# The score bias of the last cross-attention item: from VectorE adds to TensorE matmuls with ScalarE copies, and a new order

## The chip, the core and the metric

One NeuronCore of one Trainium2 chip runs the whole program. The metric is the device time of one execution in microseconds (us). PE is TensorE (PEld its weight loads), DVE is VectorE, ACT is ScalarE, POOL is GpSimd, SP is SyncE. SBUF is the on-chip memory, and PSUM the eight accumulation banks that PE writes and that DVE and ACT read.

## The reference, cut to what matters

The input x has 4 batches of 512 rows by 128. Four blocks follow one another, each added to x. Only the third and the fourth bear on the change:

```python
x = x + L0_xattn(layernorm(x), ctx, ctx)          # 16 heads of 8, 77 keys
x = x + L0_ffn(layernorm(x))                      # 2 layers: local attention + gated feed-forward
x = x + L1_xattn(layernorm(x), ctx, ctx, bias, w_out)
x = x + L1_ffn(layernorm(x))                      # two matmuls on int8-like values, gelu between

# L1_xattn
logits  = einsum('bhqd,bhkd->bhqk', q, k) + bias  # bias: 16 x 512 x 77, the same for all batches
weights = softmax(logits / sqrt(8))
out     = einsum('bhqk,bhkd->bhqd', weights, v) @ w_out
```

## The kernel before

Every engine runs one long list of instructions in a fixed order. The work is cut into items: A0 to A3 (first cross-attention, one per batch), eight blocks (batch, layer) of local attention and feed-forward, and C0 to C3 (second cross-attention). The last item, C3, is the one that the change touches.

For each engine a string in the table `ORDER` says in which order the streams of work take turns: X is the first half of a cross item (normalise, scores, exponentials), V its second half (transposes of the probabilities, times the values, output projection), Z and W the last feed-forward of an item (W is the second half of C3), P, T, U and F the local attention and feed-forward, K filler matmuls on constants that compute nothing. "X5 V3" means five steps of X and then three of V. A second string, `BANK_TURNS`, says which of the eight PSUM banks each result takes. Engines wait for one another through semaphores only, and within an engine nothing overtakes.

One tile of a C item (128 rows, 16 heads of 77 keys, 1232 columns) goes this way:

- PE: four score matmuls (L704), one per group of four heads, each 32 rows deep and 308 columns wide, into four banks. A step of X on PE is two of them, a half tile. PE works FP32 in two passes, so the trace counts two records per matmul.
- DVE: four adds (L1252), each reading a bank and the bias tile `bias_t` (`score_bias` in the code) and writing 308 columns of `probs`; then one maximum over the tile (L1267).
- POOL: adds the negative maximum (L605).
- ACT: the exponential (L1003), and thereby `probs` is ready for V.
- PE: ten transposes (L756); ACT copies them out in three pieces (L1022, `probsT`); PE: 34 small matmul records with the values (L771); ACT copies the result out (L1030, `o_raw`).

After the tiles of an item, `o_raw` is turned back (L727), divided by its sums on DVE (L1300, L1301), turned again (L737), copied by ACT (L1013), projected (L748) and added to x on DVE (L1277). Then the Z stream of that item starts: statistics (L1145 to L1153), inverse roots on POOL (L585), integers on DVE (L1159 to L1184), transposes (L806), a copy on ACT (L1046), matmuls (L812), DVE (L1338), gelu and square on ACT (L1050, L1052), maxima (L1343), integers (L1166, L1169), transposes (L818), copies (L1056), matmuls (L826), the last add (L1361), store. Exp and gelu need different tables on ACT, and a table load stands at each change. The Z stream of C2 runs between the X and V work of C3.

`probs` has two buffers, so tile t+2 may be written only when the transposes of tile t are done.

## Time and profile before

| | us |
|---|---|
| runs of the kernel before | 568.08, 570.77, 570.9 (median 570.77) |
| the profiled execution | 568.24 |
| its span, first to last instruction | 566.3 |
| outside the span | 1.94 |
| PE busy | 511.6 (90%) |
| ACT busy | 442.7 (78%) |
| DVE busy | 430.8 (76%) |
| POOL busy | 390.1 (69%) |

The shares are means over stages with different limits: PE is busy in nearly all of the stretch from 40 to 470 us and much less after it. In the rows further down the first number is the start in us from the first instruction, the second the duration. Granted clock is that of PE, 1.00 being 2.4 GHz and 0.50 being 1.2 GHz.

### The profile page before, as it was taken

How to read it: one execution, taken by the hardware profiler on the slowest of the kernel's cores; microseconds unless marked ns; L12 is line 12 of the kernel's file. 1: busy time of each engine (PE TensorE's matmuls, PEld its weight loads, DVE VectorE, ACT ScalarE, POOL GpSimd, SP SyncE). 2: the span in 40 equal slices, each digit the busy share in tenths (PEclk: the TensorE clock that was granted, in tenths of full speed). 3: DMA queues.
4: the chain of work that ended last, by engine and by line, in shares of the span. 5: the costliest groups of instructions: out<-in, count | busy, mean ns of one | idle time of the engine just before them, and what ended most of it. 6: DMA issues, size and time to landing. Idle time of an engine off the chain costs nothing.

```text
span 566.3 us, 15006 instructions
## 1 busy us (share of the span) xinstructions
PE 511.6 (90%) x5639; PEld 369.0 (65%) x5644; DVE 430.8 (76%) x1070; ACT 442.7 (78%) x1174; POOL 390.1 (69%) x239
## 2 busy tenths in 40 slices
PE   6979999999999999999999999999999997877722
PEld 4557576786678677677667758757866784644602
DVE  3879999878786675774746888666886889788787
ACT  3366787989978899988699898798789967935823
POOL 2001579898999989988879899999869265324221
PEclk9999999999999999999999999999999999986955
DMA  8900011001100210200110200020002000000000
GB/s 295 423 8 10 16 38 27 22 3 39 29 2 2 52 47 2 66 2 2 32 37 1 67 1 3 20 59 22 3 19 60 21 21 2 1 19 1 2 19 20
DMA packets 12952, 21.47 MB, mean 38 GB/s; under 512 B 1488, under 2 KB 7504, under 8 KB 12752
## 3 DMA queue, kind: packets, MB, share of 16 engines
q1 hardware_dynamic: 12448, 20.25, 12.0%
q8 instruction: 46, 0.75, 0.6%
q10 hardware_dynamic: 432, 0.25, 0.2%
q14 instruction: 26, 0.21, 0.1%
HBM read 12.11 MB, written 1.05 MB: 23 GB/s over the span
## 4 chain that ended last, share of the span: by engine, by line
PE 73%; ACT 15%; DVE 7%; issue 3%; POOL 1%; DMA 1%; ACTq 0%; DVEq 0%; POOLq 0%
PE ps L843 10%; PE ps L937 6%; PE ps L901 6%; PE ps L912 5%; PE ps L756 5%; PE ps L890 5%; PE ps L771 5%; PE ps L704 5%; PE ps L871 4%; PE ps L856 4%; PE ps L883 4%; PE ps L944 3%; PE ps L716 2%; ACT probsT L1022 2%; PE ps L865 2%
## 5 line engine op out<-in xcount | busy, mean ns | idle before, releaser
L626 POOL TENSOR_TENSOR inv_norm<-guarded,minus_half 128x16 f32<-128x16 f32 x32 | 93.2, 2913 | 4.2 <-DVE guarded L1400 4.2
L1089 ACT ACTIVATE probs_l<-ps,neg_max_l 128x128 f32<-128x128 f32 x256 | 90.7, 389 | 6.2 <-DVE neg_max_l L1407 6.0
L630 POOL TENSOR_TENSOR rot_a<-rot_a,rot_b 128x1024 f32<-128x1024 f32 x32 | 75.7, 2364 | 0.0
L642 POOL TENSOR_TENSOR probs_l<-probs_l,row_sum_l 128x1024 f32<-128x1024 f32 x32 | 60.6, 1896 | 19.7 <-DVE row_sum_l L1415 19.6
L843 PE MATMUL ps<-w_qkv,hT_l 128*128 128x512 f32 x128 | 65.5, 606 | 0.0
L1391 DVE TENSOR_TENSOR rot_a<-ps,rot 128x512 f32<-128x512 f32 x64 | 43.8, 685 | 28.4 <-ACT squares L1072 27.4
L635 POOL TENSOR_TENSOR rot_a<-rot_a,inv_norm 128x1024 f32<-128x1024 f32 x32 | 60.9, 1902 | 2.2
L1089 ACT ACTIVATION_READ_ACCUMULATOR probs_l<-ps,neg_max_l 128x1 f32 x256 | 58.6, 229 | 0.0
L1407 DVE TENSOR_REDUCE neg_max_l<-ps 128x4 f32<-128x512 f32 x64 | 42.1, 683 | 21.0 <-PE ps L871 20.8
L1022 ACT ACTIVATE probsT<-ps 128x512 f32<-128x512 f32 (+1 forms) x96 | 46.7, 539 | 14.5 <-PE ps L756 14.3
L756 PE MATMUL ps<-ident,probs 128*128 128x128 f32 x320 | 49.4, 295 | 8.5 <-ACT probs L1003 8.5
L585 POOL TENSOR_TENSOR root_Z<-spread_Z,minus_half 128x4 f32<-128x4 f32 (+1 forms) x19 | 17.4, 914 | 54.3 <-DVE spread_Z L1153 34.4
L756 PEld LDWEIGHTS ps<-ident,probs 128*128 128x128 f32 x320 | 39.9, 152 | 20.9 <-ACT probs L1003 10.5
L1003 ACT ACTIVATE probs<-probs 128x1232 f32<-128x1232 f32 x32 | 39.6, 1240 | 16.8 <-POOL probs L605 8.8
L1072 ACT ACTIVATE squares<-ps 128x512 f32<-128x512 f32 x64 | 39.2, 622 | 13.1 <-PE ps L843 8.2
L937 PE MATMUL ps<-hT_f,layer_w 128*128 128x512 f32 x96 | 46.8, 603 | 2.3 <-ACT hT_f L1119 2.2
L605 POOL TENSOR_TENSOR probs<-probs,neg_max 128x1232 f32<-128x1232 f32 x16 | 36.0, 2248 | 17.1 <-DVE neg_max L1267 17.1
L771 PE MATMUL ps<-probsT,v_flat 128*32 128x128 f32 x1088 | 41.7, 280 | 6.2 <-ACT probsT L1022 5.2
L771 PEld LDWEIGHTS ps<-probsT,v_flat 128*32 128x32 f32 x1088 | 33.1, 111 | 18.7 <-issue 16.0
L1392 DVE TENSOR_TENSOR rot_b<-ps,rot 128x512 f32<-128x512 f32 x64 | 43.6, 681 | 0.0
L704 PE MATMUL ps<-k_diag,hT 32*128 32x308 f32 x256 | 39.9, 518 | 2.8 <-ACT hT L994 1.4
L901 PEld LDWEIGHTS ps<-probsT_l,v_win 128*64 128x64 f32 x1024 | 32.5, 138 | 12.1 <-issue 10.4
(162 smaller groups left out, 1249.6 us busy)
## 6 DMA issues: line engine op xcount, KB each, us to landing
v_win<-v_win SPq DMA_DIRECT2D x56, 128.0 KB, 2.3
bias_t<-score_bias SPq DMA_DIRECT2D x1, 2464.0 KB, 17.0
layer_w<-layer SPq DMA_DIRECT2D x2, 900.0 KB, 10.7
w_qkv<-wqkv SPq DMA_DIRECT2D x2, 768.0 KB, 9.9
v_flat<-value_tables SPq DMA_DIRECT2D x4, 272.0 KB, 3.0
x_res<-x SPq DMA_DIRECT2D x4, 256.0 KB, 7.5
probs_l<-rot SPq DMA_DIRECT2D x1, 768.0 KB, 7.5
out<-x_res SPq DMA_DIRECT2D x3, 256.0 KB, 2.2
```

The lines of the kernel that those rows point to most:

```text
L626: g.tensor_tensor(inv_norm[:, t], guarded[:, t], minus_half, ALU.pow).then_inc(norms_inverted.sem, 1)
L630: g.tensor_tensor(rot_a[:, t], rot_a[:, t], rot_b[:, t % 2], ALU.add).then_inc(rot_added.sem, 1)
L635: g.tensor_tensor(qk, qk, inv_norm[:, t].unsqueeze(2).to_broadcast([P, 2 * LH, LD]), ALU.mult).then_inc(qk_ready.sem, 1)
L642: g.tensor_tensor(w, w, row_sum_l[:, t].unsqueeze(2).to_broadcast([P, LH, P]), ALU.mult).then_inc(probs_ready.sem, 1)
L704: mm(to[:, 0:GK].rearrange("p (h k) -> p h k", h=GH), hT[rows, tile(t)], k_diag[rows, n], start=True, stop=True, tile_position=(32 * grp, ...
L756: last = tr(to[:, tile(c - a)], probs[:, t % 2, tile(c)], ident)
L771: last = mm(to[strip:strip + 32, tile(region)], v_flat[:, s, PAIRS.index((grp, c))], probsT[:, tile(c)], start=(c == GROUP_CHUNKS[grp][0]) ...
L843: mm(to, hl[:, tile(t)], wqkv[:, l, k * INNER:(k + 1) * INNER], start=True, stop=True).then_inc(ps.fill(it, "QK", t, k), 1)
L901: last = mm(to[heads, c * P + j * WIN:c * P + (j + 1) * WIN], v_win[:, 2 * t + j, at:at + LD], probsT_l[:, half, c * P + j * WIN:c * P + ( ...
L937: mm(to, w1[l][:, (1 - k) * HC + c], hT_f, start=True, stop=True).then_inc(ps.fill(it, "F", c, k), 1)
L1022: a(probsT[:, first * P:end * P], ps.bank(it, "PT", t, n)[:, 0:(end - first) * P], ACT.Copy).then_inc(ps.empty(it, "PT", t, n), 1)
L1089: last = a(probs_l[:, t % 2, tile(hd)], ps.bank(it, "S", t, half)[:, tile(c)], ACT.Exp, bias=neg_max_l[:, t, hd:hd + 1], accum_out=row_sum ...
```

## The change

For C3 alone, the add of the bias moves. PE adds it: behind the two score matmuls of a half tile, which now stay open, PE multiplies the identity by the bias tile into the same two banks (`start=False`), 128 rows deep and 308 columns wide each, 16 such matmuls in all. ACT then copies each bank to `probs` (16 copies of 308 columns), and the 16 adds on DVE are gone; the maximum, POOL's add and the exponential stay. The other C items keep the adds on DVE.

The filler matmuls go from four steps to two, and `ORDER` and `BANK_TURNS` are laid anew from the first turn to the last.

```diff
+PE_BIAS = CROSS[-1:]
...
-WARM = [Warm(CROSS[0], 0, 4)]
+WARM = [Warm(CROSS[0], 0, 2)]
...
     "tensor":
-        "X1 V1 X1 Z1 X1 Z1 X1 K1 X1 K1 X4 K2 V3 X1 V4 X1 V4 X1 V6 X2 V1 X1 V1 X2 V1 X2 V4 X1 V4 X2 V1 P1 V1 X1 V2 P2 V2 "
+        "X1 V1 X1 Z1 X2 Z1 X5 V3 X1 V4 X1 V3 X1 V7 X1 V1 X3 V1 X2 V1 K1 V1 X1 V3 X1 V4 X2 V1 P1 V2 X1 P1 V1 P1 V1 P1 U1 "
...
 (PE, cross_units)
-                            mm(to[:, 0:GK].rearrange("p (h k) -> p h k", h=GH), hT[rows, tile(t)], k_diag[rows, n], start=True, stop=True,
-                               tile_position=(32 * grp, 0)).then_inc(ps.fill(it, "S", t, grp), 1)
+                            strip = mm(to[:, 0:GK].rearrange("p (h k) -> p h k", h=GH), hT[rows, tile(t)], k_diag[rows, n], start=True, stop=it not in PE_BIAS,
+                                       tile_position=(32 * grp, 0), skip_group_check=True)
+                            if it not in PE_BIAS:
+                                strip.then_inc(ps.fill(it, "S", t, grp), 1)
+                        if it in PE_BIAS:
+                            pe.wait_ge(bias_in, 16)
+                            for grp in (2 * half, 2 * half + 1):
+                                mm(ps.bank(it, "S", t, grp)[:, 0:GK], ident, score_bias[:, t, grp * GK:(grp + 1) * GK], start=False, stop=True,
+                                   skip_group_check=True).then_inc(ps.fill(it, "S", t, grp), 1)
                         yield
...
 (ACT, cross_units)
+                    if it in PE_BIAS:
+                        act.wait_ge(*(ps.full(it, "PT", t - 2, len(CHUNKS) - 1) if t >= 2 else ps.full(before(it), "PT", TILES + t - 2, len(CHUNKS) - 1)))
+                        for half in halves:
+                            for grp in (2 * half, 2 * half + 1):
+                                act.wait_ge(*ps.full(it, "S", t, grp))
+                                a(probs[:, t % 2, grp * GK:(grp + 1) * GK], ps.bank(it, "S", t, grp)[:, 0:GK], ACT.Copy).then_inc(ps.empty(it, "S", t, grp), 1)
+                            yield
...
 (DVE, cross_units)
-                    for half in halves:
+                    for half in halves if it not in PE_BIAS else ():
```

Three places of the new order follow. The line numbers of the changed kernel are 2 to 16 higher (the scores L704 are L706, the transposes L756 are L765, the exponential L1003 is L1019).

The first place is the last item, PE: from the transposes of C3's normalised rows on. `k_diag,hT` are the scores, `bias_t,ident` the bias, `probs` the transposes of exponentials, `probsT,v_flat` the product with the values, `o_raw`, `oT` and `second_w` the end of C2. Before:

```order
L688 MATMUL ps<-ident,h 128x128 x4
L727 MATMUL ps<-ident,o_raw 128x128 x4
L704 MATMUL ps<-k_diag,hT 128x308 x4
L737 MATMUL ps<-ident,oT 128x128 x4
L704 MATMUL ps<-k_diag,hT 128x308 x2
L748 MATMUL ps<-second_w,oT 128x128 x4
L704 MATMUL ps<-k_diag,hT 128x308 x2
L756 MATMUL ps<-ident,probs 128x128 x10
L704 MATMUL ps<-k_diag,hT 128x308 x4
L771 MATMUL ps<-probsT,v_flat 32x128 x17
```

Now:

```order
L690 MATMUL ps<-ident,h 128x128 x4
L736 MATMUL ps<-ident,o_raw 128x128 x4
L706 MATMUL ps<-k_diag,hT 128x308 x2
L713 MATMUL ps<-bias_t,ident 128x308 x2
L706 MATMUL ps<-k_diag,hT 128x308 x2
L713 MATMUL ps<-bias_t,ident 128x308 x2
L746 MATMUL ps<-ident,oT 128x128 x4
L757 MATMUL ps<-second_w,oT 128x128 x4
L706 MATMUL ps<-k_diag,hT 128x308 x2
L713 MATMUL ps<-bias_t,ident 128x308 x2
L706 MATMUL ps<-k_diag,hT 128x308 x2
L713 MATMUL ps<-bias_t,ident 128x308 x2
```

Each half tile has got its bias pair behind it, and the projection that ends C2 stands behind two of them.

The same place on ACT, from the exponential of C3's tile 1 to the gelu of C2's feed-forward. Before:

```order
L1003 ACTIVATE probs<-probs 128x1232
L1030 ACTIVATE o_raw<-ps 128x256
L1046 ACTIVATE int_xT<-ps 128x512
L1022 ACTIVATE probsT<-ps 128x512 x2
L1022 ACTIVATE probsT<-ps 128x256
L1003 ACTIVATE probs<-probs 128x1232
L1050 ACT_TABLE_LOAD
L1050 ACTIVATE hidden<-hidden 128x512
```

Now:

```order
L1019 ACTIVATE probs<-probs 128x1232
L1011 ACTIVATE probs<-ps 128x308 x4
L1046 ACTIVATE o_raw<-ps 128x256
L1062 ACTIVATE int_xT<-ps 128x512
L1038 ACTIVATE probsT<-ps 128x512 x2
L1038 ACTIVATE probsT<-ps 128x256
L1046 ACTIVATE o_raw<-ps 128x256
L1019 ACTIVATE probs<-probs 128x1232
L1011 ACTIVATE probs<-ps 128x308 x4
L1066 ACT_TABLE_LOAD
L1066 ACTIVATE hidden<-hidden 128x512
L1068 ACTIVATE int_T,mean_sq<-hidden 128x512
```

The copies of tile 2 stand behind the exponential of tile 1, those of tile 3 behind that of tile 2 and ahead of the table load; tile 1's `o_raw` copy has moved from behind the gelus to ahead of the exponential of tile 2.

The second place is DVE where the last block's attention output is added to its residual (`y_res`), some 30 us ahead of the last item; `d_scale`, `hidden` and `int_x` are the feed-forward of C1, `probs<-ps,bias_t` the scores of C2. Before:

```order
L1419 TENSOR_TENSOR y_res<-y_res,ps 128x512
L1175 TENSOR_TENSOR d_scale<-greatest,root_Z 128x4
L1176 TENSOR_SCALAR d_scale<-d_scale 128x4
L1177 RECIPROCAL d_scale<-d_scale 128x4
L1178 TENSOR_SCALAR d_scale<-d_scale 128x4
```

Now:

```order
L1435 TENSOR_TENSOR y_res<-y_res,ps 128x512
L1268 TENSOR_TENSOR probs<-ps,bias_t 128x308 x2
L1191 TENSOR_TENSOR d_scale<-greatest,root_Z 128x4
L1192 TENSOR_SCALAR d_scale<-d_scale 128x4
L1193 RECIPROCAL d_scale<-d_scale 128x4
L1194 TENSOR_SCALAR d_scale<-d_scale 128x4
```

Two adds of C2 stand ahead of the scales now.

The third place is PE at the start of the program, where `masks` are the fillers. Before, from the filler behind the first half tile on:

```order
L704 MATMUL ps<-k_diag,hT 128x308 x2
L953 MATMUL ps<-masks 128x256
L954 MATMUL ps<-masks 128x256
L704 MATMUL ps<-k_diag,hT 128x308 x8
L953 MATMUL ps<-masks 128x256
L954 MATMUL ps<-masks 128x256
L953 MATMUL ps<-masks 128x256
L954 MATMUL ps<-masks 128x256
L756 MATMUL ps<-ident,probs 128x128 x10
```

Now:

```order
L706 MATMUL ps<-k_diag,hT 128x308 x2
L807 MATMUL ps<-w_step,oT_l 128x2
L706 MATMUL ps<-k_diag,hT 128x308 x10
L765 MATMUL ps<-ident,probs 128x128 x10
L706 MATMUL ps<-k_diag,hT 128x308 x2
```

No filler stands ahead of the first transposes; one of the two that are left comes behind A0's projection, the other in C1's feed-forward.

## Rows read from the trace of the kernel before

**Rows 1.** The page: busy us of each engine, share of the span, instructions.

```profile
PE 511.6 (90%) x5639; PEld 369.0 (65%) x5644; DVE 430.8 (76%) x1070; ACT 442.7 (78%) x1174; POOL 390.1 (69%) x239
```

**Rows 2.** Stretches: length, busy of PE, PEld, DVE, ACT, POOL, granted clock, DMA.

```profile
40.00:470.00 430.00, 422.14 (x4823) 306.42 (x4826) 326.32 (x761) 367.08 (x1032) 354.84 (x197) 1.00 0.10 24
...
495.00:540.00 45.00, 31.89 (x326) 22.23 (x324) 36.65 (x99) 25.62 (x49) 13.64 (x9) 0.81 0.03 10
```

**Rows 3.** The chain that ended last, 495 to 540 us: start, duration, what.

```profile
498.13 0.88 PE ps L704 x7
...
499.02 1.65 DVE probs L1252 x4
...
500.89 1.45 DVE neg_max L1267
...
502.40 2.26 POOL probs L605
...
516.92 2.21 POOL probs L605
...
519.16 1.23 ACT probs L1003
...
520.41 1.28 ACT L1050
...
529.74 1.24 ACT probs L1003
...
536.35 1.07 PE ps L826 x16
```

**Rows 4.** PE in order of time: first start, duration, records of one group.

```profile
479.52 5.42 PE L937 MATMUL ps<-hT_f,layer_w 128*128 128x512 f32 x12 [1.50 <-ACT hT_f L1119]
...
501.35 0.79 PE L704 MATMUL ps<-k_diag,hT 32*128 32x308 f32 x4
...
518.01 1.40 PE L704 MATMUL ps<-k_diag,hT 32*128 32x308 f32 x4
...
521.21 2.34 PE L771 MATMUL ps<-probsT,v_flat 128*32 128x128 f32 x34
...
528.68 1.25 PE L771 MATMUL ps<-probsT,v_flat 128*32 128x128 f32 x34 [0.77 <-ACT probsT L1022]
```

**Rows 5.** ACT in order of time: copies out of PSUM, 256 and 512 columns wide.

```profile
526.82 0.36 ACT L1030 ACTIVATE o_raw<-ps 128x256 f32<-128x256 f32 x1
...
531.78 1.36 ACT L1022 ACTIVATE probsT<-ps 128x512 f32<-128x512 f32 x3 [0.26 <-PE ps L756]
```

**Rows 6.** DVE and POOL in order of time.

```profile
468.05 0.62 DVE L1175 TENSOR_TENSOR d_scale<-greatest,root_Z 128x4 f32<-128x4 f32 x1
...
508.87 0.68 DVE L1328 TENSOR_REDUCE greatest<-hidden 128x4 f32<-128x512 f32 x1
...
510.02 2.25 POOL L605 TENSOR_TENSOR probs<-probs,neg_max 128x1232 f32<-128x1232 f32 x1
```

**Rows 7.** Groups by line and shape, 495 to 540 us: count, busy, mean ns.

```profile
L1252 DVE TENSOR_TENSOR probs<-ps,bias_t 128x308 f32<-128x308 f32 x16 | 6.7, 471 | 1.4 <-PE ps L704 1.4
```

**Rows 8.** Stretches of the tail where the granted clock changes (columns as in rows 2).

```profile
502.50:505.90 3.40, 0.00 (x0) 0.00 (x0) 3.29 (x14) 1.22 (x1) 2.15 (x1) 1.00 0.00 0
505.90:509.30 3.40, 3.33 (x18) 2.51 (x18) 3.30 (x9) 1.48 (x4) 1.28 (x2) 0.50 0.00 0
...
512.70:526.40 13.70, 11.76 (x69) 7.34 (x70) 11.38 (x27) 10.04 (x19) 5.66 (x3) 0.50 0.00 0
```

**Rows 9.** The start in order of time.

```profile
14.07 0.49 DVE L1208 TENSOR_SCALAR rot_a<-rot_a,w_step 128x512 f32<-128x512 f32 x1
...
21.67 2.34 PE L756 MATMUL ps<-ident,probs 128*128 128x128 f32 x10
...
24.05 0.86 DVE L1248 TENSOR_REDUCE neg_max<-ps 128x4 f32<-128x308 f32 x2 [1.21 <-PE ps L756]
...
26.19 1.31 PE L756 MATMUL ps<-ident,probs 128*128 128x128 f32 x10
```

16 lines of the change are left out of this document (8 added, 8 removed), and 71 rows, old and new, of the table ORDER.

## The prediction

> **What bounds the kernel now.** I read the busy shares first, then the stretches, then the chain, and last single rows. The shares [rows 1] make PE the bound, and from 40 to 470 us that holds: PE is busy for 422.1 of 430 us [rows 2]. There the new order can win back 7.9 us at most, and it does the same work. The last stretch differs. From 495 to 540 us PE is busy for 31.9 of 45 us, DVE for 36.7, ACT for 25.6, and PE's granted clock is 0.81 on average [rows 2]. The chain there [rows 3] is no engine's queue but a ring, once per tile of C3: scores, adds on DVE, maximum on DVE, POOL, exponential on ACT, transposes on PE. In between stands the feed-forward of C2. The reader is to see that the chain passes from engine to engine, so that an engine with less work helps only where its own step is the late one.
>
> **The change part by part.**
>
> *What is removed.* DVE loses 16 adds of 0.47 us, 6.7 us busy [rows 7]; four in a row take 1.65 us [rows 3].
>
> *What is added on PE.* The trace has no bias matmul. Nearest is the feed-forward matmul L937, also 128 rows deep: 12 records of 512 columns in 5.42 us [rows 4], 0.45 us each. A bias matmul is two records of 308 columns: 2 x 0.45 x 308/512 = 0.54 us, 1.1 us for a half tile. The scores of a half tile take 0.79 us as a row [rows 4], of which I count some 0.5 as pace, since a row also holds the wait for its own end. So a half tile holds PE for 1.6 us, a tile for 3.2, at full clock. At half clock the score row is 1.40 [rows 4], and a half tile would be about 3.2.
>
> *What is added on ACT.* 16 copies out of PSUM. A copy of 256 columns takes 0.36 us, and one of 512, 512 and 256 together 1.36 us [rows 5], so each 512 advances by 0.5. At 308 columns that gives 0.43 for one, 0.32 as pace, and 4 x 0.32 + 0.1 = 1.4 us for a tile.
>
> *Tile 0.* I take the start of the scores as before, 498.13 us [rows 3]. Two half tiles on PE (3.2), 0.25 until the result shows, a copy (0.43): the maximum starts at 502.0 in place of 500.89, and with its 1.45 us ends at 503.5 instead of 502.3, 1.2 later. This does not reach C2's feed-forward: its statistics share DVE with the adds of tile 1, which are gone (0.85 for a half tile, half of 1.65), while its projection comes some 0.9 later behind the bias. The two cancel, and `greatest` still ends at 509.55 [rows 6].
>
> *Tile 1.* In the new order its maximum stands behind `greatest`: 509.55 to 511.0, POOL 511.05 to 513.3. POOL started it at 510.02 before [rows 6]: 1.0 later. The exponential ends at 514.6.
>
> *Tile 2.* ACT copies its four banks only behind that exponential: 514.6 to 516.0. Maximum to 517.5, POOL 517.5 to 519.8; before, POOL began at 516.92 and ended 519.13 [rows 3]. But ACT now does more ahead of the exponential: `o_raw` (0.36), `int_xT` (0.6, as any 512 columns), `probsT` (1.36) end at 518.3, then PE's product with the values (1.25 at full clock [rows 4]) ends at 519.6 and its copy at 520.0. The exponential thus starts at 520.0, against 519.16 [rows 3].
>
> *Tile 3 and the gelus.* Its copies (1.4) end at 522.65. The table load, which stood at 520.41 [rows 3], starts there: 2.25 late. From it to the exponential of tile 3 ACT is the chain: 529.74 less 520.41, 9.33 us [rows 3], of which `o_raw` (0.36) has gone elsewhere. So that exponential starts 1.9 late. The last square of C2's feed-forward is later still, since `probsT` (1.36) has moved in among the gelus. With its integers, transposes and copies I come to 2.1 us late at C2's last matmuls, 536.35 before [rows 3]. Behind them the order is the old one. The tail costs **2.1 us**; bounds 0 (the ring has slack that I don't see) and 6.5 (half clock, below).
>
> *The place ahead of it.* Two adds of C2 (0.85) now stand ahead of the scales; the first step of these took 0.62 at 468.05 [rows 6], long for four columns, with POOL at work beside it, and may now be past that. I take **0.3 us**, bounds 0 and 0.85, on the path through the last feed-forward to C3.
>
> *The start.* No filler stands ahead of the first transposes any more. They waited for a bank that DVE drains, so PE gains nothing there. The weight steps of the Z stream (three like the 0.49 at 14.07 [rows 9], and two short ones, about 1.8 us on DVE) have moved between tile 1 and tile 2, where DVE sat idle for 1.21 us [rows 9]: **0.2 us**, bounds 0 and 0.6.
>
> *The order elsewhere.* It moves hundreds of turns by a place or two. I take 0; PE's idle time bounds it at -7.9 [rows 2], and I see no reason against a few us the other way.
>
> *Clock.* In the stretch where PE did nothing the clock was full, and fell behind it: 0.50 from 505.9 to 509.3 [rows 8]. Bias matmuls now fill it, so I take full clock up to 513 and beyond. The Trainium skill says (TensorE: Matmul & The Clock Gate, Part 1) that the low rate is the default and activity lifts it, which agrees. But from 512.7 to 526.4 the trace has 0.50 with PE busy for 11.8 of 13.7 us [rows 8]: there the row goes against a plain reading of the rule. By the rule alone the tail would cost 2.1 us, by that row up to 6.5.
>
> *Sum.* 0.2 + 0.3 + 2.1 = 2.6 us on the profiled execution's own 568.24 (span 566.3 and 1.94 around it): 570.8. That execution is one of two near 568.2; the two others are near 570.8. The four have a mean of 569.5, 1.26 above the profiled one, and I add this: **572.1 us**, 1.3 above the median before, 570.77.
>
> **The rivals.**
>
> *1, faster: DVE was the late step.* DVE is the busiest engine of the last stretch (36.7 of 45 us, rows 2), and the adds lie on the chain for tile 0 and tile 2. If the rings of tiles 1 to 3 each get shorter by four adds, 3 x 1.65 = 4.95, against 1.2 lost on tile 0 and 0.5 elsewhere, the time is 569.5 - 3.2 = 566.3. The Trainium skill (Perfetto Trace Analysis, Optimizing Scalar/DVE Operations) has it so: with DVE saturated, moving work to ScalarE may pay. Against it: tile 1 waited for POOL's queue and tile 2 for `x_res` on POOL, not for DVE's adds, and ACT is the chain from 520 to 531.
>
> *2, slower: half clock under the bias pairs.* PE waits for the exponential of tile 1 from about 512.8 to 514.6. If the clock falls there, as it did at 512.7 before [rows 8], the half tile of tile 3 that stands ahead of tile 1's product costs 1.6 more and that product 1.1 more (2.34 against 1.25 [rows 4]), so the exponential of tile 2 starts 2.6 later; the other half tile adds 1.6, and the copies of tile 3 are ready 4.4 us late against my sum: 576.5. It decides when PE is slower than ACT's own list there, which has no more than 0.3 us of slack.
>
> *3, slower: the start stays at half clock.* The first transposes took 2.34 us, the next 1.31 [rows 9]; the rate rose between them, behind the fillers. Without these it may rise a tile later: transposes 1.03, product 1.1 and two score rows 0.6 each, 3.3 us: 575.4.
>
> *4, no change: the new order elsewhere pays it back.* Half of the 7.9 us idle on PE [rows 2] would be 3.9: 568.2. For it: every list is new. Against it: PE is busy for 98% there under the old order already.
>
> **How the numbers follow.** My forecast (570 to 574.5 of its own) has 0.42, rival 1 0.20, rival 2 0.18, rival 3 0.08, rival 4 0.12. About 0.5% of 570.77, 2.85 us, is what a measurement can tell: faster is below 567.9, slower above 573.6. Faster: rival 1 and a little of rival 4, 0.23. Slower: rivals 2 and 3 and the upper end of the forecast, 0.34. Same: 0.43. The range takes in rival 1 and rival 2 with half a us each: 565.8 to 577.0.
>
> **What would show it.** In the profile after: the four copies of tile 2 behind the exponential of tile 1 and the table load for the gelus 2 us later, counted from the scores of tile 0; a maximum of tile 1 that starts right behind `greatest`; bias records of 0.27 us pace at full clock. A bias pair near 2.2 us would be rival 2, transposes of 2.3 us behind 26 us rival 3, a table load earlier than 22.3 us behind the first scores rival 1, and first scores of C3 away from 498.1 rival 4. I am wrong if POOL's or DVE's order leaves slack that the copies fill, or if the clock in the tail is another than I took.

## The result, and the profile after

| | before | after |
|---|---|---|
| runs beside each other | 568.08, 570.77, 570.9, 568.37 | 576.68, 576.24, 573.39, 576.1 |
| median, us | 569.57 | 576.17 |
| ratio (95% interval) | | 1.0117 (1.0085 to 1.0148) |
| the profiled execution, us | 568.24 | 576.68 |
| its span, us | 566.3 | 574.9 |

The change costs 6.6 us. The forecast was 572.1, its range 565.8 to 577.0: the time lies inside the range, at its upper end, and on the side (slower by over 0.5%) that had a chance of 0.34; the likeliest case was "same". The runs of one kernel lie in groups some 2.6 us apart (most of those of the kernel before near 568.2 and near 570.8, some near 567), so that a median depends on which group holds the middle run, and the ratio is the figure to read.

The profiled span grew by 8.6 us. The busy shares of the page, to be read beside [rows 1], say that DVE lost 5 us and PE gained 13, of which the eight bias pairs, at 1.23 us each further down, make 9.8. ACT hardly moved, although it has 16 copies more (5.9 us): the new order has 20 table loads on ACT where the old one has 24, at 1.28 us each.

```profile
PE 524.7 (91%) x5668; PEld 378.0 (66%) x5672; DVE 425.6 (74%) x1054; ACT 442.9 (77%) x1186; POOL 390.7 (68%) x239
```

To see where the 8.6 us are, I cut the span at two instructions that both kernels have: the first transposes of A1's normalised rows on PE (an end of the start), and the first scores of C3.

| piece | before | after | difference |
|---|---|---|---|
| first instruction to A1's transposes | 36.98 | 39.82 | +2.84 |
| from there to C3's first scores | 461.15 | 462.63 | +1.48 |
| from there to the end of the span | 68.17 | 72.45 | +4.28 |

**The tail.** The chain of waits of the changed kernel (start, duration, what), to be read beside [rows 3]:

```profile
502.45 0.79 PE ps L706 x4
503.24 1.23 PE ps L713 x4
504.47 0.72 PE ps L706 x4
505.19 1.25 PE ps L713 x4
...
506.46 0.43 ACT probs L1011
...
514.67 1.45 DVE neg_max L1283
516.19 2.26 POOL probs L607
518.47 1.24 ACT probs L1019
...
522.28 1.23 PE ps L713 x4
...
523.57 1.27 PE ps L780 x34
...
524.86 0.15 ACT o_raw L1046
...
525.14 1.22 ACT probs L1019
526.37 1.27 ACT probs L1011 x4
527.65 1.28 ACT L1066
...
531.60 0.97 ACT probsT L1038 x2
...
533.84 0.27 ACT probsT L1038
...
536.70 1.24 ACT probs L1019
```

The same ring turns, with other members. DVE's adds are gone from it, and in their place stand PE's bias pairs (L713) and ACT's copies (L1011). A half tile takes 0.72 for its scores and 1.23 to 1.25 for its bias, 1.95 us in all, and one bias pair of tile 3 (522.28) stands right ahead of tile 1's product with the values (523.57), whose copy (`o_raw`, 524.86) ACT makes before the exponential of tile 2; and ACT, which carries the exponentials and the gelus too, stands in the chain with the four copies of tile 3 right ahead of the table load (526.37, 527.65).

**The start.** PE in order of time, beside [rows 9]:

```profile
22.34 2.39 PE L765 MATMUL ps<-ident,probs 128*128 128x128 f32 x10
...
26.00 2.34 PE L780 MATMUL ps<-probsT,v_flat 128*32 128x128 f32 x34
28.27 2.18 PE L765 MATMUL ps<-ident,probs 128*128 128x128 f32 x10
```

The second transposes took 1.31 from 26.19 on before; now they start at 28.27 and take 2.18. The rows between have their long durations too: the product with the values takes 2.34, as in the half-clock part of the tail before [rows 4]. DVE shows who waits for it:

```profile
16.08 0.86 DVE L1264 TENSOR_REDUCE neg_max<-ps 128x4 f32<-128x308 f32 x2 [3.03 <-PE ps L706]
...
23.33 0.49 DVE L1224 TENSOR_SCALAR rot_a<-rot_a,w_step 128x512 f32<-128x512 f32 x1
...
30.49 0.86 DVE L1264 TENSOR_REDUCE neg_max<-ps 128x4 f32<-128x308 f32 x2 [2.29 <-PE ps L765]
```

At 16.08 DVE has waited 3.03 us, a time in which the weight steps used to run (0.49 at 14.07, [rows 9]). They now run at 23.33, with no wait behind them. The last line shows DVE waiting 2.29 us for the slow transposes.

**The middle and the clock.** Stretches, with the columns of [rows 2]:

```profile
50.60:57.40 6.80, 6.80 (x54) 5.11 (x53) 5.81 (x21) 3.37 (x6) 2.25 (x3) 0.50 0.07 20
502.40:531.80 29.40, 24.78 (x185) 15.69 (x186) 19.06 (x45) 17.64 (x37) 10.97 (x7) 1.00 0.01 3
531.90:542.10 10.20, 7.05 (x66) 5.94 (x70) 6.50 (x17) 8.93 (x19) 2.20 (x2) 0.50 0.00 0
```

From 50.6 to 57.4 us the granted clock is 0.50 with PE busy all the time; the profile of the kernel before has no such stretch. In the tail the clock is full from the first scores to 531.8, where it was 0.50 in most of the stretches of [rows 8], and falls to 0.50 among the gelus, where PE waits 5.09 us for ACT's copies.

### The profile page after: what moved, and what is told of

Its sections match the earlier page's. It is cut to its first block, busy times and chain, and to the rows that moved or that the text cites. A ratio compares the mean times of both kernels' runs of the same rounds, so it can differ in the third digit from the quotient of the medians.

```text
span 574.9 us, 15063 instructions
## 1 busy us (share of the span) xinstructions
PE 524.7 (91%) x5668; PEld 378.0 (66%) x5672; DVE 425.6 (74%) x1054; ACT 442.9 (77%) x1186; POOL 390.7 (68%) x239
## 4 chain that ended last, share of the span: by engine, by line
PE 75%; ACT 15%; DVE 5%; issue 3%; POOL 1%; DMA 1%; SPq 0%; DVEq 0%; ACTq 0%
PE ps L852 9%; PE ps L706 6%; PE ps L765 6%; PE ps L946 6%; PE ps L910 5%; PE ps L921 5%; PE ps L780 5%; PE ps L865 5%; PE ps L892 4%; PE ps L899 4%; PE ps L880 4%; PE ps L953 3%; PE ps L725 2%; ACT probsT L1038 2%; PE ps L874 2%
## 5 line engine op out<-in xcount | busy, mean ns | idle before, releaser
L1105 ACT ACTIVATION_READ_ACCUMULATOR probs_l<-ps,neg_max_l 128x1 f32 x256 | 60.4, 238 | 0.0
L1019 ACT ACTIVATE probs<-probs 128x1232 f32<-128x1232 f32 x32 | 39.7, 1243 | 16.5 <-DVE probs L1273 9.8
L765 PE MATMUL ps<-ident,probs 128*128 128x128 f32 x320 | 49.9, 296 | 2.6 <-ACT probs L1019 1.9
L780 PE MATMUL ps<-probsT,v_flat 128*32 128x128 f32 x1088 | 43.8, 289 | 8.6 <-ACT probsT L1038 7.1
L765 PEld LDWEIGHTS ps<-ident,probs 128*128 128x128 f32 x320 | 39.8, 153 | 17.3 <-issue 12.1
L780 PEld LDWEIGHTS ps<-probsT,v_flat 128*32 128x32 f32 x1088 | 34.7, 115 | 19.2 <-issue 17.3
L706 PE MATMUL ps<-k_diag,hT 32*128 32x308 f32 x256 | 43.8, 508 | 2.3 <-ACT hT L1003 1.7
```

The source lines that it names most:

```text
L706: strip = mm(to[:, 0:GK].rearrange("p (h k) -> p h k", h=GH), hT[rows, tile(t)], k_diag[rows, n], start=True, stop=it not in PE_BIAS, tile ...
L765: last = tr(to[:, tile(c - a)], probs[:, t % 2, tile(c)], ident)
L780: last = mm(to[strip:strip + 32, tile(region)], v_flat[:, s, PAIRS.index((grp, c))], probsT[:, tile(c)], start=(c == GROUP_CHUNKS[grp][0]) ...
L1105: last = a(probs_l[:, t % 2, tile(hd)], ps.bank(it, "S", t, half)[:, tile(c)], ACT.Exp, bias=neg_max_l[:, t, hd:hd + 1], accum_out=row_sum ...
```

## The experiments

Three questions were open. Which of the three pieces costs what in runs, not only in one profile? What makes the start slow: the fillers, the weight steps, or something else? And in the tail, is it the bias on PE, the copies on ACT, or the order? Two theories stood against each other for the tail: that the ring got longer by its new members, so that the loss follows the late first tile and ACT's copies; and that DVE or PE's clock was the late step, so that the change could still pay if its order were mended.

This table carries the traces that follow. The first column is the distance from A1's transposes to C3's first scores. The others are counted from C3's first scores: the starts of tile 0's maximum, of `greatest` in C2, of tile 2's exponential and of the table load for the gelus, the end of C2's last square, the start of tile 3's exponential, and the end of the span. All in us.

| kernel | A1 to C3 | max 0 | greatest | exp 2 | load | last square | exp 3 | end |
|---|---|---|---|---|---|---|---|---|
| before | 461.15 | 2.76 | 10.74 | 21.03 | 22.28 | 28.79 | 31.61 | 68.17 |
| after | 462.63 | 4.67 | 11.32 | 22.69 | 25.20 | 32.94 | 34.25 | 72.45 |
| front_only | 461.90 | 2.76 | 10.74 | 21.14 | 22.39 | 28.89 | 31.72 | 68.32 |
| tail_only | 461.33 | 4.67 | 11.33 | 22.59 | 25.10 | 32.85 | 34.16 | 71.83 |
| no_bias_mm | 461.24 | 2.50 | 9.04 | 20.98 | 23.49 | 31.23 | 32.54 | 71.27 |
| t3_dve | 461.26 | 4.66 | 11.32 | 23.36 | 24.59 | 32.35 | 33.66 | 71.30 |
| ring_order | 463.78 | 2.75 | 12.66 | 19.04 | 22.76 | 30.38 | 32.93 | 70.64 |
| mid_only | 460.13 | 2.76 | 10.73 | 21.14 | 22.39 | 28.89 | 31.72 | 68.39 |
| mid_fill | 460.18 | 2.76 | 10.74 | 20.91 | 22.16 | 28.66 | 31.48 | 67.70 |
| mid_ring2 | 460.16 | 2.76 | 10.74 | 20.31 | 22.03 | 28.70 | 31.25 | 68.36 |
| t1_mid | 462.66 | 2.75 | 9.30 | 20.82 | 22.07 | 28.58 | 31.41 | 68.03 |

The edits are cut: where an order string is shown in part or not at all, the rest of the lists and the bank turns move with it as the text says.

The times of the runs, each against runs of the kernel before on the same chip:

| kernel | median | before | ratio (95% interval) | us |
|---|---|---|---|---|
| front_only | 572.43 | 569.11 | 1.0040 (1.0017 to 1.0063) | +2.3 |
| tail_only | 572.04 | 569.11 | 1.0065 (1.0042 to 1.0087) | +3.7 |
| old_start | 571.85 | 569.11 | 1.0047 (1.0024 to 1.0070) | +2.7 |
| no_fillers | 571.99 | 569.11 | 1.0036 (1.0014 to 1.0058) | +2.0 |
| no_bias_mm | 570.62 | 570.32 | 1.0030 (1.0006 to 1.0055) | +1.7 |
| t3_dve | 571.79 | 570.32 | 1.0033 (1.0011 to 1.0055) | +1.9 |
| ring_order | 571.09 | 570.32 | 1.0030 (1.0008 to 1.0052) | +1.7 |
| mid_only | 567.41 | 570.32 | 0.9958 (0.9940 to 0.9976) | -2.4 |
| mid_fill | 566.70 | 568.40 | 0.9962 (0.9936 to 0.9987) | -2.2 |
| mid_ring2 | 568.50 | 568.40 | 0.9994 (0.9966 to 1.0022) | -0.3 |
| after_fill | 575.13 | 568.95 | 1.0107 (1.0075 to 1.0139) | +6.1 |
| t1_mid | 566.60 | 568.95 | 0.9958 (0.9939 to 0.9977) | -2.4 |

The last column is the ratio less one, times 569.5. It is the one to read.

### Two halves of the change

**front_only** has the new order up to C3's start, and behind it the old order, with the adds on DVE.

```diff
-PE_BIAS = CROSS[-1:]
+PE_BIAS = [(CROSS[-1], t) for t in ()]
...
```

> The lists of the changed kernel up to the start of C3, and from there the lists of the kernel before, with all 16 bias adds on VectorE: the new order of the first 500 us alone. Theory (the loss has two places, the start with a later rise of TensorE's clock and the bias in the last item): 2.5 to 4.5 us above the kernel before, first scores of C3 near 502.4 us, and behind them the same distances as before, exponential of tile 3 31.6 us behind the first scores. Rival (all of the loss lies in the last item): within 1 us of the kernel before.

Measured: +2.3 us. **tail_only** is the counterpart: the old order and four filler steps up to C3's start, and behind it the bias on PE, the copies on ACT and the new order.

```diff
-WARM = [Warm(CROSS[0], 0, 2)]
+WARM = [Warm(CROSS[0], 0, 4)]
...
-        "X1 V1 X1 Z1 X2 Z1 X5 V3 X1 V4 X1 V3 X1 V7 X1 V1 X3 V1 X2 V1 K1 V1 X1 V3 X1 V4 X2 V1 P1 V2 X1 P1 V1 P1 V1 P1 U1 "
+        "X1 V1 X1 Z1 X1 Z1 X1 K1 X1 K1 X4 K2 V3 X1 V4 X1 V4 X1 V6 X2 V1 X1 V1 X2 V1 X2 V4 X1 V4 X2 V1 P1 V1 X1 V2 P2 V2 "
```

> The lists of the kernel before up to the start of C3, and from there the lists of the changed kernel, with the bias on TensorE and the copies on ScalarE. Theory (two places): 3 to 4.2 us above the kernel before, first scores of C3 near 498.1 us, last matmuls of C2's feed-forward 42.0 us behind them instead of 38.2, the bias pair 1.25 us at full clock. Rival (the move of the bias is free and the order of the first 500 us costs it all): within 1 us of the kernel before.

Measured: +3.7 us. The two halves sum to 6.0 of the 6.6. By the table of traces the tail of tail_only is that of after step for step up to the exponential of tile 3 (4.67, 11.33, 25.10, 34.16; its end is 0.6 earlier), and the tail of front_only that of before: the tail's loss is its own, and does not hang on the start.

### The start

**old_start** is after with the old lists of the first 37 us: the four early filler steps are back, and so are the weight steps' old places and the old turns of the banks.

```diff
-WARM = [Warm(CROSS[0], 0, 2)]
+WARM = [Warm(CROSS[0], 0, 6)]
...
-        "X1 V1 X1 Z1 X2 Z1 X5 V3 X1 V4 X1 V3 X1 V7 X1 V1 X3 V1 X2 V1 K1 V1 X1 V3 X1 V4 X2 V1 P1 V2 X1 P1 V1 P1 V1 P1 U1 "
+        "X1 V1 X1 Z1 X1 Z1 X1 K1 X1 K1 X4 K2 V3 X1 V4 X1 V4 X1 V6 X1 V1 X3 V1 X2 V1 K1 V1 X1 V3 X1 V4 X2 V1 P1 V2 X1 P1 "
...
-        "X1 Z1 X1 Z1 V1 X4 Z1 X6 V1 Z2 V1 X3 V2 X1 Z1 X3 P1 X2 P3 X1 V1 P3 V1 P1 X1 P1 X1 V1 T2 X1 Z1 P1 V1 U1 X1 P2 X1 "
+        "X2 V1 Z3 X10 V1 Z2 V1 X3 V2 X1 Z1 X3 P1 X2 P3 X1 V1 P3 V1 P1 X1 P1 X1 V1 T2 X1 Z1 P1 V1 U1 X1 P2 X1 T1 X1 T1 P2 "
```

> The changed kernel with the first 37 us of the lists of the kernel before (fillers among the first scores, weight steps ahead of tile 0); the two fillers that come later stay. Theory (the clock rises a tile later without the fillers): the second transposes take 1.31 us again instead of 2.18, A1's normalised rows are turned near 37.0 us instead of 39.8, and 2.5 to 4 us less than the changed kernel in all. Rival (what is lost at the start is waited away later by a kernel bound elsewhere): within 1 us of the changed kernel. A second half-clock stretch near 50 to 57 us that stays would show that it has a cause of its own.

Measured: +2.7 us, against +6.6 for after: the old start gives back nearly 4. A1's transposes stand at 36.37 in its trace, and the early rows on PE are short again:

```profile
21.70 1.80 PE L765 MATMUL ps<-ident,probs 128*128 128x128 f32 x10
...
24.40 1.25 PE L780 MATMUL ps<-probsT,v_flat 128*32 128x128 f32 x34 [0.17 <-issue]
25.58 1.31 PE L765 MATMUL ps<-ident,probs 128*128 128x128 f32 x10
```

**no_fillers** is the kernel before without its fillers, and nothing else.

```diff
-WARM = [Warm(CROSS[0], 0, 4)]
+WARM = [Warm(CROSS[0], 0, 0)]
...
-        "X1 V1 X1 Z1 X1 Z1 X1 K1 X1 K1 X4 K2 V3 X1 V4 X1 V4 X1 V6 X2 V1 X1 V1 X2 V1 X2 V4 X1 V4 X2 V1 P1 V1 X1 V2 P2 V2 "
+        "X1 V1 X1 Z1 X1 Z1 X6 V3 X1 V4 X1 V4 X1 V6 X2 V1 X1 V1 X2 V1 X2 V4 X1 V4 X2 V1 P1 V1 X1 V2 P2 V2 P1 V3 U1 X1 P1 "
```

> The kernel before without its four filler steps, nothing else moved. Theory (the fillers are what lifts the clock ahead of the second transposes): these take about 2.2 us instead of 1.31, and the time is 2 to 3.5 us above the kernel before. Rival (the weight steps that moved on VectorE, not the fillers, delayed the start): within 0.5 us of the kernel before.

Measured: +2.0 us. PE and DVE in order of time:

```profile
24.07 2.34 PE L778 MATMUL ps<-probsT,v_flat 128*32 128x128 f32 x34
26.35 2.20 PE L763 MATMUL ps<-ident,probs 128*128 128x128 f32 x10
```

```profile
28.58 0.86 DVE L1262 TENSOR_REDUCE neg_max<-ps 128x4 f32<-128x308 f32 x2 [2.30 <-PE ps L763]
```

It is the picture of after: the product at 2.34, the second transposes at 2.20, and DVE waiting 2.30 us for them. To take away work that computes nothing is enough for that. A1's transposes stand at 37.95, 1.0 late; in after they are 2.84 late, so the fillers alone are not all of the start. One profile of before is a weak measure here, though: in the ten traces that have the old start, A1 stands between 35.48 and 37.04, 36.2 in the mean, and before is among the latest.

The slow rows are those of PE's lower clock. mid_only (below) has the old start and shows it between its first fillers and its first transposes, which take 2.34 us there too:

```profile
16.50:23.00 6.50, 6.50 (x30) 4.30 (x22) 5.29 (x14) 2.11 (x3) 0.00 (x0) 0.50 1.09 440
```

In the other traces the record of the clock begins only at its rise, and a stretch ahead of it counts as 1.00. That rise stands where the rows turn fast: between 20.3 and 24.8 us in the ten traces with the old start (the last rise in mid_only is at 23.3), at 26.3 in after_fill, and at 28.2 in no_fillers, 28.0 in front_only and 30.1 in after, the three that have no filler ahead of the first transposes.

**after_fill** puts four filler steps back among the first scores of after.

```diff
-WARM = [Warm(CROSS[0], 0, 2)]
+WARM = [Warm(CROSS[0], 0, 6)]
...
-        "X1 V1 X1 Z1 X2 Z1 X5 V3 X1 V4 X1 V3 X1 V7 X1 V1 X3 V1 X2 V1 K1 V1 X1 V3 X1 V4 X2 V1 P1 V2 X1 P1 V1 P1 V1 P1 U1 "
+        "X1 V1 X1 Z1 X2 Z1 K1 X1 K1 X4 K2 V3 X1 V4 X1 V3 X1 V7 X1 V1 X3 V1 X2 V1 K1 V1 X1 V3 X1 V4 X2 V1 P1 V2 X1 P1 V1 "
```

> The changed kernel with four filler steps put back among the first scores, at the places that they had in the kernel before; the weight steps on VectorE and everything else stay as in the changed kernel. Theory (the fillers decide when the clock first rises): the second transposes at 1.31 us, A1's normalised rows turned near 37 us, and the time as that of old_start, 2 to 4 us below the changed kernel. Rival (the weight steps between tile 1 and tile 2 on VectorE are a cost of their own): 1 to 2 us above old_start.

Measured: +6.1 us, an interval that takes in the 6.6 of after, and further above old_start than either expectation had it. The rows say why little came of it:

```profile
23.66 2.34 PE L765 MATMUL ps<-ident,probs 128*128 128x128 f32 x10
...
26.82 1.28 PE L780 MATMUL ps<-probsT,v_flat 128*32 128x128 f32 x34
28.03 1.31 PE L765 MATMUL ps<-ident,probs 128*128 128x128 f32 x10
```

The product and the second transposes are fast again (1.28 and 1.31), yet the first transposes start at 23.66 instead of 22.34, since in this list the fillers stand on the path and no longer in a wait. A1 comes at 38.82, 1.0 earlier than in after, but no earlier than in front_only (38.78), which has the new start without fillers and happened to be fast again from 27.99 on. So the start's loss belongs to fillers and order together, as far as six runs of after_fill and four of after can tell. Which of the weight steps and the bank turns carries the rest was not tried apart.

### The tail

**no_bias_mm** is tail_only without the 16 bias matmuls: the scores close themselves, ACT still copies, and C3's scores go without their bias.

```diff
-                            strip = mm(to[:, 0:GK].rearrange("p (h k) -> p h k", h=GH), hT[rows, tile(t)], k_diag[rows, n], start=True, stop=it not in PE_BIAS,
+                            strip = mm(to[:, 0:GK].rearrange("p (h k) -> p h k", h=GH), hT[rows, tile(t)], k_diag[rows, n], start=True, stop=True,
...
-                            if it not in PE_BIAS:
-                                strip.then_inc(ps.fill(it, "S", t, grp), 1)
-                        if it in PE_BIAS:
-                            pe.wait_ge(bias_in, 16)
-                            for grp in (2 * half, 2 * half + 1):
-                                mm(ps.bank(it, "S", t, grp)[:, 0:GK], ident, score_bias[:, t, grp * GK:(grp + 1) * GK], start=False, stop=True,
-                                   skip_group_check=True).then_inc(ps.fill(it, "S", t, grp), 1)
+                            strip.then_inc(ps.fill(it, "S", t, grp), 1)
```

> tail_only (lists of the kernel before up to C3, those of the changed kernel behind it) without the 16 bias matmuls: the scores close themselves, ScalarE still copies them, and C3's scores lack their bias. Theory (TensorE's bias pairs are the first half of the loss in the last item, the copies behind the exponentials the second): the maximum of tile 0 starts 2.8 to 3.4 us behind the first scores instead of 4.7, the table load for the gelus 22.5 to 23.5 us behind them instead of 25.2, and 1 to 2 us are left of the 3.5 that tail_only lost. Rival (ScalarE's copies alone cost it, TensorE has room): the same time as tail_only within 0.5 us.

Measured: +1.7 against +3.7 for tail_only, so by the ratios the bias on PE is about half of the loss (the intervals overlap a little). In the trace the maximum of tile 0 starts at 2.50 (4.67 with the bias) and `greatest` at 9.04 (11.33). But less and less of it is left: 1.6 at the exponential of tile 2 (20.98 against 22.59), 0.6 at the end (71.27 against 71.83), so that the size of the bias's part stays open between 0.6 and 2.0. ACT's list is what remains, with the copies of tile 3 between exponential and load:

```profile
517.91 1.22 ACT L1012 ACTIVATE probs<-probs 128x1232 f32<-128x1232 f32 x1
519.03 1.37 ACT L1004 ACTIVATE probs<-ps 128x308 f32<-128x308 f32 x4
520.42 1.28 ACT L1059 ACT_TABLE_LOAD   x1
```

The clock is against it too: without the bias matmuls the granted clock of the tail falls back to 0.78, where tail_only had 0.98.

```profile
497.00:530.00 33.00, 21.05 (x189) 14.17 (x190) 21.94 (x52) 22.55 (x47) 13.26 (x8) 0.78 0.01 2
```

```profile
498.30:531.00 32.70, 25.86 (x206) 16.59 (x210) 21.21 (x48) 21.06 (x45) 12.24 (x7) 0.98 0.01 2
```

**t3_dve** is tail_only with the adds of tile 3 back on DVE, between its first steps behind C2's feed-forward matmuls. (In this kernel and those below, `PE_BIAS` holds single tiles, and the code asks for `(it, t)`.)

```diff
-PE_BIAS = CROSS[-1:]
+PE_BIAS = [(CROSS[-1], t) for t in (0, 1, 2)]
```

> tail_only with the bias of tile 3 back on VectorE (between the first three readings of the feed-forward's products), tiles 0 to 2 stay on TensorE and ScalarE. Theory (ScalarE's list from the exponential of tile 2 to the last square is the chain, so the four copies of 1.37 us ahead of the table load lie on it in full): 1.0 to 1.5 us less than tail_only. Rival (the ring of the tiles is late and not ScalarE's list): no difference from tail_only within 0.5 us.

Measured: +1.9, by the ratios 1.8 better than tail_only, though the intervals overlap; in the trace the tail is 0.5 shorter (71.30). The table load stands right behind the exponential now:

```profile
521.66 1.22 ACT L1018 ACTIVATE probs<-probs 128x1232 f32<-128x1232 f32 x1
522.89 1.28 ACT L1065 ACT_TABLE_LOAD   x1
...
519.35 1.99 PE L779 MATMUL ps<-probsT,v_flat 128*32 128x128 f32 x34 [1.20 <-ACT probsT L1037]
```

The copies of tile 3 cost 1.37 of ACT on the chain and are gone, but the load is only 0.5 earlier (24.59 against 25.10): the product with the values of tile 1 takes 1.99 in place of 1.27 in after, and the exponential behind it is 0.8 later than in tail_only. More than half of the gain goes there. The granted clock is 0.50 from 519.7 to 526.5 here, where that of tail_only is 1.00 up to 529.8, so this run mixes the copies with the clock.

Each of the two runs takes out one part of the move, and their tails in the traces are still 3.1 us longer than that of before. The new order of the tail with all adds left on DVE was not run, so its share of the loss stays open.

**ring_order** is the kernel before with only the order of C3's ring changed (POOL's tile 1 ahead of C2's second root, the products and exponentials of tiles 1 and 2 ahead of C2's integers), bias on DVE.

```diff
-        "V1 Z1 V2 Z1 V1 Z1 V4 Z1 V1 X1 V1 X2 V1 X1 V1 X1 V3 X2 V3 Z1 V1 Z2 X1 Z1 X1 V1 Z1 V9 Z2 V1 Z2 V2 Z1 V2 W3 Z3 W2 "
-        "Z2 W1 Z1",
+        "V1 Z1 V2 Z1 V1 Z1 V4 Z1 V1 X1 V1 X2 V1 X1 V1 X1 V3 X2 V5 X1 Z1 X1 Z4 V9 Z2 V1 Z2 V2 Z1 V2 W3 Z3 W2 Z2 W1 Z1",
...
-        "X1 V1 X1 V3 X1 V1 Z1 V3 X1 Z4 V4 X1 V5 Z2 V1 Z2 V1 W2 Z1 W1 Z2 W2 Z2",
+        "X1 V1 X1 V3 X1 V5 X1 Z5 V3 X1 V5 Z2 V1 Z2 V1 W2 Z1 W1 Z2 W2 Z2",
```

> The kernel before, all adds on VectorE, with six moves in the lists of the last item: GpSimd adds the maximum of tile 1 ahead of the second inverse root and that of tile 2 ahead of the bias row of x_res; TensorE does the rest of tile 1 ahead of the transposes of C2's integers; ScalarE does tile 1's copies and the exponential of tile 2 ahead of the integers' copy; VectorE adds tile 3's bias ahead of the feed-forward's first product. Theory (the ring waited for the order of the lists on GpSimd and ScalarE, not for VectorE's adds): the exponential of tile 2 starts 17 to 18.5 us behind the first scores instead of 21.0, and the time is 1.5 to 3 us below the kernel before. Rival (VectorE's adds are what was late): within 0.5 us of the kernel before.

Measured: +1.7 us. The ring did turn faster: the exponential of tile 2 at 19.04, 2.0 earlier than before. But `greatest` came 1.9 later (12.66), the last square 1.6 later and the end 2.5 later. DVE and POOL, in order of time:

```profile
508.88 3.04 DVE L1173 TENSOR_SCALAR hidden<-x_res,mv_Z,root_Z 128x128 f32<-128x128 f32 x4
...
516.54 2.25 DVE L1190 TENSOR_SCALAR d_scale<-d_scale 128x4 f32<-128x4 f32 x1
```

```profile
509.04 2.28 POOL L605 TENSOR_TENSOR probs<-probs,neg_max 128x1232 f32<-128x1232 f32 x1 [0.46 <-DVE neg_max L1281]
...
516.52 2.25 POOL L605 TENSOR_TENSOR probs<-probs,neg_max 128x1232 f32<-128x1232 f32 x1 [2.90 <-DVE neg_max L1281]
```

In both places a scaling step of DVE stands still while POOL works on its 1232 columns. This is told on its own at the end.

### The middle alone, and what could be built on it

**mid_only** keeps what neither half needs: the old start (as in old_start), the new order from there to C3, and the old tail with the adds on DVE.

```diff
-PE_BIAS = CROSS[-1:]
+PE_BIAS = [(CROSS[-1], t) for t in ()]
...
-WARM = [Warm(CROSS[0], 0, 2)]
+WARM = [Warm(CROSS[0], 0, 6)]
```

> The first 37 us and the last item in the lists of the kernel before, and in between the lists of the changed kernel with its two late fillers: the new order of the middle alone. Theory (start, middle and last item add up; front_only lost 2.4 and no_fillers 2.2): 0 to 1 us below the kernel before. Rival (part of what front_only lost lies in the middle): 1 to 2 us above it.

Measured: -2.4 us, faster than both kernels. From A1 to C3 the trace has 460.13 against 461.15. So the new order of the middle is worth 1.0 in the trace. The other 1.4 of the runs is not explained by it; the part that the clock has in it is told below. All eight traces with the new middle have 20 table loads on ACT, all six with the old one 24: 5.1 us of ACT that the new order saves. Whether the 1.0 us comes from that was not tried apart.

**mid_fill** adds 94 filler steps in seven of PE's waits of mid_only's tail, to see what the low clock there costs.

```diff
-WARM = [Warm(CROSS[0], 0, 6)]
+WARM = [Warm(CROSS[0], 0, 100)]
...
-        "V3 Z2 X1 Z2 F1 V1 F7 V1 Z1 V1 Z1 V2 Z2 V4 Z1 V1 X1 V1 X2 V1 X1 V1 X1 V3 X2 V3 Z1 V1 Z2 X1 Z1 X1 V1 Z1 V9 Z2 V1 "
+        "V3 Z2 X1 Z2 F1 V1 F7 V1 Z1 V1 Z1 V2 Z2 V4 Z1 V1 X1 V1 X2 V1 X1 V1 X1 K14 V3 X2 V1 K10 V2 Z1 V1 Z2 X1 Z1 X1 V1 "
+        "Z1 V3 K12 V6 Z2 V1 Z2 V2 Z1 V2 K24 W3 K10 Z3 K20 W2 K4 Z2 W1 Z1",
```

> mid_only (start and last item in the lists of the kernel before, the middle in those of the changed kernel) with 94 more filler steps in seven gaps of TensorE's list behind C3's scores, 4 to 24 in each, all where TensorE was idle for 1.5 to 7 us. Theory (the last item and what follows lose to the half clock that comes behind TensorE's gaps): granted clock near 1.0 in the last 60 us, tile 0's transposes 1.3 us instead of 2.4, and 1.5 to 3 us less than mid_only. Rival (what TensorE loses there lies beside other work): within 0.5 us of mid_only. A third way: a row of fillers that runs at half clock holds up what stands behind it, and the time is 1 to 3 us above mid_only.

Measured: -2.2 us, no different from mid_only. The clock did rise; the same two stretches of mid_only, and then of mid_fill:

```profile
495.00:530.00 35.00, 22.02 (x205) 15.43 (x205) 29.57 (x75) 19.65 (x35) 13.22 (x8) 0.80 0.03 9
530.00:564.00 34.00, 11.79 (x122) 8.22 (x121) 25.18 (x90) 13.49 (x28) 5.59 (x8) 0.63 0.05 16
```

```profile
495.00:530.00 35.00, 26.71 (x276) 19.93 (x276) 30.41 (x76) 19.63 (x35) 13.22 (x8) 0.95 0.03 9
530.00:563.00 33.00, 22.12 (x238) 17.91 (x236) 24.26 (x88) 13.35 (x28) 5.59 (x8) 1.00 0.06 17
```

At 0.95 and 1.00 in place of 0.80 and 0.63, the tail is 0.7 us shorter (67.70 against 68.39). Most of PE's low clock in the old tail lay beside work of other engines.

**mid_ring2** is mid_only with the ring's order of ring_order, except that C2's second root stays ahead of POOL's tile 1.

```diff
-        "Z1 X1 F1 X1 Z1 X2 Z2 X1 Z1 X2 Z2 W2 Z1 W2 Z2",
+        "Z1 X1 F1 X1 Z1 X2 Z2 X2 Z1 X1 Z2 W2 Z1 W2 Z2",
...
```

> mid_only with the moves of ring_order in the last item, except that GpSimd keeps the second inverse root ahead of tile 1's maximum. Theory (in ring_order VectorE's steps on single scalars stood still while GpSimd worked on 1232 columns, 2.25 us instead of 0.17 for one of four columns and 3.04 instead of 1.11 for the normalised rows; here only one of the two clashes is left): greatest ends as in the kernel before, 11.4 us behind the first scores, the exponential of tile 2 starts near 17.5 us instead of 21.0, the first gelu near 22 instead of 23.6, and the time is 0.5 to 1.5 us below mid_only. Rival (the first gelu is late for another reason, the order of the feed-forward's products): within 0.5 us of mid_only or above it, as ring_order was above the kernel before.

Measured: -0.3 us, no better than mid_only; in the trace the tail is as long (68.36). The exponential of tile 2 comes 0.8 earlier and the last square only 0.2. The clash of ring_order is here too:

```profile
510.73 2.25 DVE L1192 TENSOR_SCALAR d_scale<-d_scale 128x4 f32<-128x4 f32 x1
```

**t1_mid** is mid_only with the bias on PE for tile 1 alone, the one tile whose adds on DVE stand right around C2's last add and ahead of its statistics; its maximum moves behind them.

```diff
-PE_BIAS = CROSS[-1:]
+PE_BIAS = [(CROSS[-1], t) for t in (1,)]
...
```

> mid_only (start and last item in the lists of the kernel before) with the bias moved to TensorE and the copies to ScalarE for tile 1 alone, where ScalarE is idle and VectorE's adds stand around the end of C2's projection; VectorE does that projection, the statistics and the normalised rows ahead of tile 1's maximum. Theory (VectorE's adds were not the late step, GpSimd's place for tile 2 waits for integers that wait for tile 2's maximum): greatest ends near 10.3 us behind the first scores instead of 11.4, the exponential of tile 2 still starts near 21 us, and the time is within 0.7 us of mid_only. Rival (the adds are the late step, and the move pays where ScalarE has room): the exponential of tile 2 near 19.5 us and 1 to 2 us less than mid_only.

Measured: -2.4 us, as mid_only. DVE is relieved where it seemed late: `greatest` starts at 9.30, 1.4 earlier. But the exponential of tile 2 comes only 0.3 earlier (20.82):

```profile
516.08 1.27 POOL L620 TENSOR_TENSOR x_res<-x_res,second_w 128x512 f32<-128x512 f32 x1 [3.54 <-DVE int_x L1185]
517.31 2.25 POOL L607 TENSOR_TENSOR probs<-probs,neg_max 128x1232 f32<-128x1232 f32 x1
```

POOL stands behind its add to `x_res`, which has waited 3.54 us for the integers of C2; tile 2 is queued behind that. What DVE gains, POOL's queue absorbs.

## Why the prediction missed, point by point

That the time lies inside the range is in part luck. The range's upper end came from rival 2, at 576.5, which did not come; the time got there by the start and the tail, both sized too small, and by a half-clock stretch that the prediction did not have.

**The start, 0.2 us (bounds 0 and 0.6): this term failed.** It said that PE gains nothing from fillers ahead of transposes that wait, and priced only the moved weight steps. Against before the profiles have +1.8 (front_only) to +2.84 (after), against the mean of the ten traces with the old start 2.6 to 3.6, and in runs the start is worth 3.9 (after against old_start) to 4.7 (front_only against mid_only); what the runs have above the profiles stays open. Rival 3, at 3.3 us and a chance of 0.08, had the mechanism and nearly the size: transposes of 2.3 behind 26 us were its sign, and they are there (2.18 at 28.27). What I overlooked is that fillers in a wait may do something other than fill it: with them the clock rose at 20.3 to 24.8 us, without them at 28.0 to 30.1.

**The tail, 2.1 us (bounds 0 and 6.5): right in sign and mechanism, too small.** It measured 3.7 in runs (tail_only), and 3.66 (tail_only) to 4.28 (after) in the profiles. Step by step, counted from the first scores:

- A half tile was put at 1.6 and takes 1.95: the scores advance by 0.72, not 0.5, and the bias pair by 1.23, not 1.1. Tile 0's maximum is 1.9 late, not 1.2.
- "The two cancel, and `greatest` still ends at 509.55": it starts 0.6 later instead. The projection that it follows starts 3.0 late on PE, and its add on DVE 1.5 late, rather than 0.9.
- Tile 1's maximum right behind `greatest` (514.45 to 514.67; ACT's copies of tile 1, which the sum did not count, end at 514.45 as well, and the chain goes by them), the copies of tile 2 behind its exponential (519.60), those of tile 3 ahead of the table load: as foretold.
- The exponential of tile 2 was to be 0.84 late by ACT's list. It is 1.66 late, and by ACT's list indeed: tile 1's product and its `o_raw` copy come last, behind the bias pair at 522.28. At full clock the sum had no wait for that half tile; only rival 2 had the place, at half clock. POOL ends at 524.96, less than 0.2 ahead of the exponential (525.14), so that a shorter list on ACT alone would have given back no more than that.
- The table load: 2.25 foretold, 2.92 measured, namely 1.66 and the 1.37 of the copies, less 0.1.
- From the load to tile 3's exponential, 9.33 became 9.05, the foretold shape. But the `probsT` copies among the gelus (0.97 and 0.27 in the chain) push the last square 4.15 late. I let 1.9 grow to only 2.1 behind it; C2's last matmuls are 3.81 late, so that its integers and transposes pass the delay on nearly whole.

**The adds ahead of the scales, 0.3:** from that `y_res` to C3's first scores it is 31.10 in place of 30.92 us, 0.2. This term held.

**The order elsewhere, 0:** missed the other way. It brings 1.0 to 1.2 in the traces (460.13 to 460.18 for the new middle, 461.15 to 461.33 for the old), and with the clock's part perhaps more (mid_only, -2.4). "It does the same work" was wrong of ACT, which has four table loads less. Rival 4 had the direction.

**The clock.** The forecast of full clock through the tail's first half held: 1.00 to 531.8. Rival 2 (half clock under the bias pairs) did not come; its own terms, 1.6, 1.1 and 1.6, add up to 4.3 and not 4.4. The plain reading of the rule in the Trainium skill (TensorE: Matmul & The Clock Gate, Part 1), that activity lifts the rate, agrees with 0.98 with the bias matmuls and 0.78 without; the fall at 50.6 us goes against it, as PE had been busy without a gap there, 6.80 of 6.80 us from 43.8 on. But that clock was worth little in the old tail: 0.7 us in mid_fill.

**Rival 1, DVE as the late step (0.20):** false. no_bias_mm and t1_mid bring `greatest` 2.3 and 1.4 us earlier than tail_only and mid_only have it, and 0.6 and 0.4 of that reach the end. The rule of the Trainium skill behind it (Perfetto Trace Analysis, Optimizing Scalar/DVE Operations) is that with DVE saturated moving work to ScalarE may pay. That condition did not hold here: DVE was busy for 36.7 of 45 us [rows 2], and what it waited for and who waited for it lay elsewhere.

**The sum in the profile:** 2.84 at the start, 4.28 in the tail, about -1.1 for the new order, and 2.6 for the half-clock stretch at 50 us: 8.6, the difference of the spans. In runs, 4.7 - 2.4 + 3.7 = 6.0 of 6.6, which is front_only and tail_only again.

**The stretch at 50 us**, which the prediction did not have, does not need the change. The distance from A1 to C3 shows it by two pairs: the new order has 460.13 to 460.18 without it (mid_only, mid_fill, mid_ring2, after_fill) and 462.63 to 462.82 with it (after, old_start), the old order 461.15 to 461.33 without and 463.78 to 463.83 with it (ring_order, no_fillers). Here is the stretch in ring_order, whose lists up to C3 are those of the kernel before, between 45 and 60 us:

```profile
45.00:60.00 15.00, 14.66 (x133) 11.10 (x133) 11.96 (x37) 9.22 (x20) 2.25 (x3) 0.77 0.04 10
```

It costs 2.5 to 2.7 us by these pairs, about as far as the groups of runs lie apart. t1_mid, with the new order, fits too: it has 0.50 from 46.5 to 49.9 and again from 80.6 to 84.0, together as long as the 6.8 us of the others, and 462.66. front_only has 0.50 from 82.6 to 86.0 alone, and 461.90. That the groups are executions with and without such stretches is argued and not shown, since each kernel has one profile. The runs of t1_mid speak for it: four near 566.1 have a mean clock of 0.966, those near 568.7 one of 0.960, and the difference is what 6.8 us at 0.50 make. Others do not sort so: of the changed kernel's four runs the shortest, 573.39, has the lowest clock, 0.956 against 0.963. How much of mid_only's 2.4 us is a rarer stretch and how much is order stays open for the same reason.

## What to carry to other kernels

Price an offload at the pace of its rows, not at what they are worth in bandwidth, and follow it to the engine that receives it: ACT here had an exponential, a table load and gelus waiting in the same list, and the 1.4 us of copies ahead of them stood on the chain in full. Fillers that look idle are part of the start: ask what the rows behind them run at before you take them out, and put them where their engine waits, since in another list they stand on the path. Where an edit bundles a new order with a new split of work, run the two apart: here the new order of the middle alone was faster than both kernels.
